# Attention and a tree of experts: attending in 64x64 tiles of TensorE's array

**Trace summary.** One profiled execution on the slowest core, in us unless ns is written; L12 is line 12 of the kernel. 1 busy time (PEld: TensorE's weight loads), 2 busy tenths in 40 slices (PEclk: granted clock), 3 DMA queues, 4 the chain that ended last, 5 costly groups with the idle time before them and its releaser, 6 DMA issues.

```text
span 1007.0 us, 35421 instructions
## 1 busy us (share of the span) xinstructions
PE 986.9 (98%) x11030; PEld 843.4 (84%) x11030; DVE 732.6 (73%) x3149; ACT 876.7 (87%) x3049; POOL 624.1 (62%) x909
## 2 busy tenths in 40 slices
PE   5899999999999999999999999999999999999998
PEld 4688888888888888888888888888888888888886
DVE  4777777777777777767777777877777777777764
ACT  4889889889888989888998898998888888899895
POOL 1666566656666656666666666665666565666563
PEclk9999999999999999999999999999999999999999
DMA  4000000000000000000000000000000000000000
GB/s 136 7 8 12 12 8 8 8 11 11 9 8 6 11 11 12 6 11 6 11 11 11 7 11 6 11 11 12 6 9 8 11 11 11 7 6 11 7 7 12
DMA packets 23505, 12.49 MB, mean 12 GB/s; under 512 B 4592, under 2 KB 22768, under 8 KB 23408
## 3 DMA queue, kind: packets, MB, share of 16 engines
q1 hardware_dynamic: 23408, 11.55, 4.8%
HBM read 7.35 MB, written 4.19 MB: 11 GB/s over the span
## 4 chain that ended last, share of the span: by engine, by line
PE 96%; ACT 1%; DMA 1%; DVE 1%; issue 1%; SPq 1%; DVEq 0%; ACTq 0%
PE ps_o L367 19%; PE ps_s L335 16%; PE ps_s L322 16%; PE ps_w L385 9%; PE ps_t L281 8%; PE ps_t L283 6%; PE ps_t L282 6%; PE ps_x L281 4%; PE ps_x L283 4%; PE ps_x L282 4%; PE ps_w L421 2%; PE ps_x L411 1%; PE ps_w L393 1%; DMA bv_b<-in_bv 1%; PE ps_x L429 1%
## 5 line engine op out<-in xcount | busy, mean ns | idle before, releaser
L798 POOL TENSOR_TENSOR p_sb<-p_sb,inv 128x256 f32<-128x256 f32 (+1 forms) x512 | 413.6, 829 | 295.3 <-DVE inv L527 295.3
L691 ACT ACTIVATE p_sb<-p_sb,low 128x128 f32<-128x128 f32 (+1 forms) x1024 | 457.2, 453 | 66.7 <-DVE low L536 66.2
L536 DVE CUSTOM_DVE_ANT_0 p_sb<-ps_s,mask 128x128 f32<-128x128 f32 (+1 forms) x1024 | 301.9, 351 | 131.8 <-PE ps_s L322 126.8
L691 ACT ACTIVATION_READ_ACCUMULATOR p_sb<-p_sb,low 128x1 f32 x1024 | 201.2, 196 | 0.0
L367 PE MATMUL ps_o<-pt_sb,v_sb 128*64 128x256 f32 (+1 forms) x2048 | 194.7, 332 | 0.2 <-DVE pt_sb L522 0.2
L367 PEld LDWEIGHTS ps_o<-pt_sb,v_sb 128*64 128x64 f32 x2048 | 126.8, 136 | 75.4 <-issue 37.9
L335 PE MATMUL ps_s<-ident,p_sb 128*128 128x128 f32 x1536 | 188.9, 273 | 0.2 <-DVE low L536 0.2
L322 PE MATMUL ps_s<-qk 64*64 64x128 f32 (+3 forms) x4096 | 171.7, 304 | 1.1 <-ACT qk L703 1.0
L335 PEld LDWEIGHTS ps_s<-ident,p_sb 128*128 128x128 f32 x1536 | 170.8, 140 | 0.9 <-issue 0.7
L281 PE MATMUL ps_t<-xt_hi,wqk_hi 128*128 128x256 f32 x512 | 158.7, 310 | 5.3 <-ACT qk L703 5.3
L283 PE MATMUL ps_t<-xt_hi,wqk_lo 128*128 128x256 f32 x512 | 144.9, 283 | 0.0
(11 more groups left out here) (85 smaller groups left out, 1383.4 us busy)
## 6 DMA issues: line engine op xcount, KB each, us to landing
xin<-in_x SPq DMA_DIRECT2D x64, 64.0 KB, 2.3
out<-res SPq DMA_DIRECT2D x64, 64.0 KB, 2.1
wqt<-in_wq_t SPq DMA_DIRECT2D x2, 256.0 KB, 3.3
wkt<-in_wk_t SPq DMA_DIRECT2D x2, 256.0 KB, 4.6
wv_f<-in_wv SPq DMA_DIRECT2D x1, 512.0 KB, 6.7
bv_b<-in_bv SPq DMA_DIRECT2D x1, 512.0 KB, 8.2
wo_f<-in_wo SPq DMA_DIRECT2D x1, 512.0 KB, 4.0
lvt<-in_leaf_values_t SPq DMA_DIRECT2D x1, 128.0 KB, 2.8
```

What stands on the lines that cost most here:

```text
L536: last = V.tensor_tensor_reduce(p_sb[p % PBUF][:, h, lo:hi], ps_s[p % 2][h][:, lo:hi], mask[:, lo:hi], 1.0, MASKED, ALU.add, ALU.min, low[ ...
L691: last = A.activation(p_sb[p % PBUF][:, h, lo:hi], p_sb[p % PBUF][:, h, lo:hi], ACT.Exp, bias=low[p % LBUF][:, h, t:t + 1], scale=-1.0, ac ...
L798: last = G.tensor_tensor(s[:, :, lo:hi], s[:, :, lo:hi], r[:, :, t:t + 1].to_broadcast([P, 2, hi - lo]), ALU.mult)
```

**Old kernel.**

| | us |
|---|---|
| median of 3 runs | 1008.89 (1006.43 to 1009.08) |
| profiled execution | 1008.84, span 1007.0 |
| PE busy | 986.9 (98%) |
| PEld busy | 843.4 (84%) |
| ACT busy | 876.7 (87%) |
| DVE busy | 732.6 (73%) |
| POOL busy | 624.1 (62%) |
| PE granted clock | 0.996 |

**Task.**

```python
xn = _layernorm(x, axis=-1)
# attention: 16 heads of 64
Q = einsum('hmd,bsm->bshd', W_Q, xn) + b_Q      # K and V alike
QK = einsum('bqhd,bkhd->bhqk', Q, K)
soft = softmax(where(causal, -inf, QK) / sqrt(64), axis=-1)
attn = einsum('bhqk,bkhd->bqhd', soft, V)
a = einsum('em,bqe->bqm', W_O, attn.reshape(b, q, 1024)) + b_O
# tree: 255 gates, 256 leaves
gate = sigmoid((xn @ Wq.T) @ routers.T)
leaf_prob = product of the 8 branch probabilities on each leaf's path
f = (leaf_prob @ leaf_values) @ Wout_w.T + Wout_b
out = x + a + f
```

**Patch.**

- `attend` is in two halves. Each half takes the keys on partitions 0 to 63 (r = 0) for one pair of the quad and those on 64 to 127 (r = 1) for the other, in 64x64 tiles (rows r, columns h), and only the queries that see those keys. The second half swaps the pairs. The halves stand after each of the slot's two `scores`.
- The quad's first pair is attended in ps_o, its second in ps_x, the bank that V, gates, leaves and transposed x use. All of these now wait for `at_split`, and the first half of attending waits for what last lay in ps_x.
- V is made per quad of heads (256 columns for both halves of the positions), four times a row, so one v_sb and one xt_hi/xt_lo are held and not two.
- The rounding of the attended first pair is DVE's, that of the second ACT's; the splits are two on DVE.
- TensorE's loop body is one row (29 turns) and not two (14 turns); the other engines keep two.
- Several pieces move within the slots, and the split of the value weights moves from the beginning into slots -1 and 0.

```diff
-    VH = 512
-    VQ = QT * E // VH
     WP = 512 // P
 
 
+
     QUADS = PAIRS // 2
+    VH = E // QUADS
     SLOTS = BATCH * QUADS
-    LOOP = 2 * QUADS
-    FIRST, START = -1, 2 * QUADS
-    TURNS = (SLOTS - START) // LOOP - 1
-    END = START + TURNS * LOOP
-    PLOOP = 2 * LOOP
+    FIRST, FIRST_ROW = -1, 2
...
-        xt_hi = [sb(f"xt_hi{i}", [DM, SEQ], f32r) for i in range(2)]
-        xt_lo = [sb(f"xt_lo{i}", [DM, SEQ], f32r) for i in range(2)]
-        v_sb = [sb(f"v_sb{i}", [P, QT, E]) for i in range(2)]
+        xt_hi = sb("xt_hi", [DM, SEQ], f32r)
+        xt_lo = sb("xt_lo", [DM, SEQ], f32r)
+        v_sb = sb("v_sb", [P, QT, E])
...
         ps_t = bank("ps_t")
         ps_o = bank("ps_o")
         ps_w = bank("ps_w")
+
         ps_x = bank("ps_x")
+        ps_at = (ps_o, ps_x)
...
+            SEEN_BY = (((0, 0, HALF), (0, P, 2 * P), (1, P, 2 * P)), ((0, 0, 2 * P), (1, 3 * HALF, 2 * P)))
+
+            def attend(q, half, turn):
                 b, n = q // QUADS, 2 * (q % QUADS)
-                if n == 0:
-                    wait(pe, v_kept, VQ * (b + 1), turn, 2 * VQ)
-                if q == 0:
-                    pe.wait_ge(lw_kept, 1)
-                for h in range(2):
-                    wait(pe, pt_kept[h], 2 * q + 2, turn, PLOOP)
-
-                wait(pe, at_split, q, turn, LOOP)
-                for j in range(2):
-                    for k, (lo, hi, c) in enumerate(((0, 2 * P, 0), (2 * P, 3 * P, P))):
+                if half == 0:
+                    for h in range(2):
+                        wait(pe, pt_kept[h], 2 * q + 2, turn, PAIRS)
+
+
+                    wait(pe, at_split, 2 * q, turn, 2 * QUADS)
+                    now = q + V_LAG
+                    wait(pe, v_kept, min(now + 1, SLOTS), turn, QUADS)
+                    if now % QUADS == 3:
+                        wait(pe, xt_split, min(now // QUADS + 2, BATCH), turn, 1)
+                    if now % QUADS == 1:
+                        wait(pe, leaft_split, now // QUADS, turn, 1)
+                else:
+
+                    wait(pe, half_attended, 4 * (q + 1), turn, 4 * QUADS)
+                pe.sem_inc(attending_begun, 1)
+
+                for i in range(3):
+                    for r in (1, 0):
+                        if i == len(SEEN_BY[r]):
+                            continue
+                        j = r ^ half
+                        k, lo, hi = SEEN_BY[r][i]
+                        keys = slice(r * HALF, (r + 1) * HALF)
                         for h in range(2):
                             col = (2 * (n + j) + h) * DH
-                            last = nc.tensor.matmul(ps_o[h * DH:(h + 1) * DH, j * SEQ + c:(j + 1) * SEQ],
-                                                    v_sb[b % 2][:, k, col:col + DH],
-                                                    pt_sb[(2 * q + j) % TBUF][:, h, lo:hi],
-                                                    start=(j == 0 and k == 0), stop=(k == 1),
+                            last = nc.tensor.matmul(ps_at[j][h * DH:(h + 1) * DH, lo:hi],
+                                                    v_sb[keys, k, col:col + DH],
+                                                    pt_sb[(2 * q + j) % TBUF][keys, h, k * P + lo:k * P + hi],
+                                                    start=(half == 0 and i == 0),
+                                                    stop=(half == 1 and i == len(SEEN_BY[r]) - 1),
                                                     skip_group_check=True)
-                last.then_inc(pv_done, 1)
+                            if i == len(SEEN_BY[r]) - 1:
+
+                                last.then_inc(pv_done if half else half_attended, 1)
 
             def project_out(q, turn):
                 b, n, i = q // QUADS, 2 * (q % QUADS), q % 2
-                wait(pe, at_rounded, q + 1, turn, LOOP)
-                wait(pe, at_split, q + 1, turn, LOOP)
+
+                wait(pe, at_split, 2 * (q + 1), turn, 2 * QUADS)
                 if q == 0:
                     pe.wait_ge(wo_split, 1)
+                    pe.wait_ge(lw_kept, 1)
                 if n == 0:
 
-                    wait(pe, out_made, b, turn, 2)
+                    wait(pe, out_made, b, turn, 1)
                 for k, (w, at) in enumerate(((wo_hi, at_hi), (wo_lo, at_hi), (wo_hi, at_lo))):
                     for j in range(2):
                         last = nc.tensor.matmul(ps_w[:, 0:SEQ], w[:, n + j, :], at[i][:, j, :],
@@ -388,7 +421,7 @@
                 last.then_inc(wo_done, 1)
 
...
             def gate_logits(b, turn):
                 if b == 0:
                     pe.wait_ge(rw_split, 1)
-                wait(pe, v_kept, VQ * b + 3, turn, 2 * VQ)
+
+                wait(pe, v_kept, QUADS * b + 2, turn, QUADS)
+                wait(pe, at_split, 2 * (QUADS * b + 1 - V_LAG) + 1, turn, 2 * QUADS)
                 for t in range(QT):
                     c = slice(t * P, (t + 1) * P)
-                    last = split_product(ps_x[:, t * LEAVES:(t + 1) * LEAVES], xt_hi[b % 2][:, c],
-                                         xt_lo[b % 2][:, c], rw_hi[:], rw_lo[:])
+                    last = split_product(ps_x[:, t * LEAVES:(t + 1) * LEAVES], xt_hi[:, c],
+                                         xt_lo[:, c], rw_hi[:], rw_lo[:])
                 last.then_inc(logits_done, 1)
 
             def transpose_leaves(b, turn):
-                wait(pe, leaf_made, b + 1, turn, 2)
-                wait(pe, v_kept, min(VQ * (b + 1) + 2, VQ * BATCH), turn, 2 * VQ)
+                wait(pe, leaf_made, b + 1, turn, 1)
+
+                wait(pe, v_kept, min(QUADS * (b + 1) + 1, SLOTS), turn, QUADS)
+                wait(pe, at_split, 2 * (QUADS * (b + 1) - V_LAG) + 1, turn, 2 * QUADS)
                 for c in range(LC):
                     for t in range(QT):
...
-            def values(b, j, turn):
-
-                if j == 0:
-                    wait(pe, xt_split, b + 1, turn, 2)
+            def values(b, n, turn):
+
+                if n == 0:
+                    wait(pe, xt_split, b + 1, turn, 1)
+                    wait(pe, at_split, 2 * (QUADS * b - 1 - V_LAG) + 1, turn, 2 * QUADS)
+                elif n == 1:
+                    wait(pe, leaft_split, b, turn, 1)
+                    if b == 0:
+                        pe.wait_ge(v_kept, 1)
+                elif n == 2:
+                    wait(pe, tanh_made, b + 1, turn, 1)
                 else:
-                    wait(pe, v_kept, VQ * b + j, turn, 2 * VQ)
-                if j == 2:
-                    wait(pe, leaft_split, b, turn, 2)
-                if j == 3:
-                    wait(pe, tanh_made, b + 1, turn, 2)
-                t, c = j // (E // VH), j % (E // VH)
-                r = slice(t * P, (t + 1) * P)
-                if b == 0 and j == 0:
+                    wait(pe, v_kept, QUADS * b + n, turn, QUADS)
+                    wait(pe, at_split, 2 * (QUADS * b + n - 1 - V_LAG) + 1, turn, 2 * QUADS)
+                if b == 0 and n == 0:
                     pe.wait_ge(wv_split, 1)
-                split_product(ps_x[:], xt_hi[b % 2][:, r], xt_lo[b % 2][:, r], wv_hi[:, c * VH:(c + 1) * VH],
-                              wv_lo[:, c * VH:(c + 1) * VH]).then_inc(v_done, 1)
+                c = slice(n * VH, (n + 1) * VH)
+                for t in range(QT):
+                    r = slice(t * P, (t + 1) * P)
+                    last = split_product(ps_x[:, t * VH:(t + 1) * VH], xt_hi[:, r], xt_lo[:, r], wv_hi[:, c],
+                                         wv_lo[:, c])
+                last.then_inc(v_done, 1)
 
             def slot(q, turn):
                 b, n = q // QUADS, q % QUADS
                 if is_quad(q):
                     scores(2 * q, turn)
+                if is_quad(q - V_LAG):
+                    attend(q - V_LAG, 0, turn)
+                if is_quad(q):
                     scores(2 * q + 1, turn)
                 if is_quad(q - V_LAG):
-                    attend(q - V_LAG, turn)
+                    attend(q - V_LAG, 1, turn)
                 if n == 0 and is_row(b - 2):
                     transpose_out(b - 2, turn)
                 if is_quad(q + 1):
@@ -463,8 +510,12 @@
                 if q == 0:
                     make_lw()
                     values(0, 0, None)
-                if n < 3 and is_row(b):
-                    values(b, n + 1, turn)
+                if n == 0 and is_row(b - 1):
+                    transpose_leaves(b - 1, turn)
+                if n == 1 and is_row(b):
+                    gate_logits(b, turn)
+                if n == 2 and is_row(b):
+                    values(b, 3, turn)
                 if n == 3 and 0 < b + 1 < BATCH:
                     values(b + 1, 0, turn)
                 if is_quad(q + 1):
@@ -473,10 +524,10 @@
                     leaves_out(b - 1, turn)
                 if is_quad(q - O_LAG):
                     project_out(q - O_LAG, turn)
-                if n == 0 and is_row(b - 1):
```

(185 more changed lines are left out.)

61 lines of the change are left out of this document (30 added, 31 removed).

**Predicted.** TensorE was taken to bound the kernel (96% of the chain that ended last). 1009 us less 15 saved plus 35 of stands gave about 1029; weighing 1017 and 1010 as alternatives, it took 1018 us, range 985 to 1045.

**After the run.** The kernel now needs 5.6% more time.

The changed kernel takes 1064.57 us (median of 4 runs, 1063.4 to 1065.65) against 1008.44 us: 1.056 times as long, 95% interval 1.0539 to 1.0581. It is slower by 56 us; the forecast was 1018 us, with a range up to 1045.

The account below looks back on a forecast made before the run.

Parts of the forecast that it names:

- TensorE's stands: Before the first half of attending, three slots of four: TensorE waits for DVE to empty ps_x, 1.1 us a row, 35 us.
- the saving: In attending: 64x64 tiles at the scores' rate save 0.21 us a quad, 27 us over 128 quads; half taken, 15 us.
- some 10 us that the forecast took off its own sum: From about 1029 to 1018 us: full 27 us saved gives 1017, part of the stand hidden gives 1010.
- the copy's latency: After V's last product: matmul 0.28 us, DVE's bias 0.69, signalling about 0.1; TensorE covers 0.11 + 0.62, stands 0.3 us.
- the 27 us: In attending: a quad costs 1.25 us at the scores' rate where it took 1.46, 0.21 less over 128 quads.
- DVE's extra rounding and split fit in its idle time: On DVE: two more operations of about 0.42 us, less some width, add no time.
- twice as many products of half the width: In V on TensorE: the doubled, half-width products were counted as even, no time gained or lost.
- More loop-backs of TensorE cost about as much as the later split of the value weights gives back: The value weights' later split gives back 2 us at the start; TensorE's additional loop-backs cost about as much.

**Why the prediction was wrong.**

The direction was right, slower, and so was the main mechanism; the size was not: 10 us were forecast and 56 measured. Two terms of the sum were mis-sized by nearly the same amount: TensorE's stands, 35 us, measured 61, and the saving, 15 us, measured 40. These errors cancel, by luck. What makes the miss of 46 us is what stood at nothing: VectorE's (DVE's) loop turn, 17 us, and the rest of the new order, 13 us. To that come some 10 us that the forecast took off its own sum (1029 us, named as 1018, in part because some of a stand might hide; none did) and 5 us that stay unattributed.

**The main cause of the slowdown, forecast but sized at half.** The second pair of each quad is attended in ps_x, the bank in which V's products and the transposed x are handed to DVE. In three of a row's four slots (n = 1, 2, 3) something has been put there last, and one block of scores later TensorE must have the bank back. It stands. Forecast was 1.1 us a row, 35 us; the trace has 1.97 us a row, 61 us over 31 rows. The step that failed was to count the copy's latency from the last matmul as if DVE were waiting for it and handed over in 0.1 us. In the slot n = 2 it was waiting, and the stand was 0.35 us, as forecast (0.3). In n = 1 DVE still had the next row's statistics to do, in its order before V's bias, and began 0.57 us after the matmul had ended:

```profile
504.95 0.46 DVE L596 BATCH_NORM_STATS2 stats<-xin 128x6 f32<-128x128 f32 x2
505.57 0.25 DVE L601 BATCH_NORM_AGGREGATE mv<-stats 128x2 f32<-128x6 f32 x2 [0.16 <-DVE stats L596]
505.77 0.69 DVE L627 TENSOR_TENSOR v_sb<-ps_x,bv_b 128x512 f32<-128x512 f32 x1
```

(the changed kernel's timeline of DVE; TensorE's last product of V started at 504.92 and took 0.28 us.) That stand was 0.89 us. In n = 3, behind the split of x, it was 0.74 us and not 0.5: DVE began 0.13 us after the transposes had ended, and TensorE 0.26 us after DVE. Shown by experiment: with DVE's copies of what lies there last cut to a quarter of their columns the kernel took 1028.2 us, with the copies in the middle of a slot cut alike 1060.0 us, against 1064.6. Cutting the first gains 36 us, cutting the others 5, though DVE was relieved of 40 us and of 24.

**The saving, sized at 15 us and really 40.** The forecast took the rate from the scores, 1.25 us for two blocks against 1.46 us for attending, and halved the 27 us for fear of the uneven products and of the 20 instructions a block. The rate was right: undisturbed, the two halves of attending took 0.57 and 0.70 us, which saves 25 us. The second part was missed wholly: the scores got cheaper too, 0.55 to 0.59 us a block where they had 0.63, another 15 us. That this comes from the tiles' form, which no longer changes between scores and attending, is borne out by the kernel with the tiles alone put back to 128x64 in the new places: there the scores between two halves took 0.71 us, each half 0.80 us and the kernel 1122.3 us, 58 us more than the changed one. Those 58 us are not the saving against the kernel before, which did not mix the two forms so often; the 40 us are read from the starts in the two traces. So the tiles save what they were made to save, and more is lost around them, most of it at the bank.

**A cost that the forecast dismissed.** "DVE's extra rounding and split fit in its idle time": by sum they do, DVE is 75% busy. But they lie at the end of its slot, and DVE's loop turn came to lie 0.63 us before the scores and not 1.94 us (with the old attending put back, and the extra work gone, it lay 1.78 us before them). From the turn's branch to the next instruction that DVE did not hold it took 2.8 us, so in every second row the first mask came 2.6 us after the scores had started, TensorE's transposes waited for it, and the row took 33.07 us where its neighbour took 31.54. With DVE's loop body made 14 rows long, nothing else changed, the kernel took 1047.7 us: 17 us of the 56.

**The rest.** With the old attending put back into the changed kernel it took 1021.5 us. So 13 us come with what is left of the change, mostly in the slot with the leaves, where V's products wait behind the leaves' split for the bank; the forecast had no term for this order. That V was made in twice as many products of half the width cost next to nothing where TensorE did not wait (a quarter of a row's V took 0.80 us and had taken 0.78), as forecast. The single terms, 61 + 17 + 13 - 40, make 51 us of the 56; they were measured in different kernels, and how they add up in the changed one was not tested.

**TensorE's loop.** "More loop-backs of TensorE cost about as much as the later split of the value weights gives back" (2 us) had the loop wrong in kind. The turns of the one-row loop cost next to nothing (0.21 us on the sequencer, while matmuls are queued). With the body two rows long again the changed kernel took 1097.7 us, 33 us more: TensorE stood 13 times at the turn, 28 us in all, and its queue fetched ten times the instructions. Recorded matmuls of a quad's attending, each with its load, are 40 where they had been 16, and that is most of what made two rows so long.

Not tried: attending both pairs in one bank in 64x64 tiles, so that ps_x would not be needed. The Trainium skill (TensorEngine Tiling (Array Packing), Gotcha 1: PSUM Pressure) says that different row tiles can't access one PSUM bank at the same time; no run here shows it.

**What to carry to other kernels.**

When a change gives a bank a second user, write down for each slot what lies in it last, which engine must empty it, and what that engine has in its order before that; the copy's latency alone is the best case. A saving on the engine that bounds can be lost where another engine is asked to answer within one block of its work. And look where an engine's loop turn lies: work added at the end of its slot can push the turn into the time in which others wait for it, here with the engine at 75% busy.

**What was not expected of the hardware.**

- A loop turn of VectorE took 2.76 to 2.99 us from a branch that was taken to the first instruction that it didn't hold, with a body of 335 recorded instructions (before) as with one of 376 (after); with the old attending in the new order (340) it was 2.76 to 3.06 us. In every one of these kernels it is there; whether it costs time depends on where it lies.
- TensorE's turn cost 0.21 us on its sequencer with 975 and with 1,487 recorded instructions in the body, and 3.8 to 4.2 us with about 1,940, when its queue fetched 2.49 MB and not 0.25 MB. The Trainium skill (Runtime: NRT & Kernel Launch, Instruction fetch mechanics) gives PE's instruction memory as 2048 instructions and says that a taken branch to a target outside what is held must fetch it; a step between 1,487 and 1,940 records is near it, but 1,940 is still under 2048; a few matmul records are missing from a trace, and no run here shows the length at which the step comes.
- Between two blocks of work of the same 64x64 tiles a block of 320 f32 columns cost 0.55 us; with a change of the tiles' form before and behind it 0.71 us.
